# Two GRU recurrences on one core: constant waits on TensorE, and the products of a step in the order r, candidate, z

## What was changed

PE takes the body's count off its semaphores. Where a semaphore is waited for by PE, a product of PE now also subtracts 8 from it once a body (4 for the two halves of `anew_ready`, which is split by the step's parity), through the update that a product carries. Every wait in the loops then compares with a constant, which a product carries itself; `alone()` goes. Only `agated_ready`, `akept_ready` and `logits_copied` stay register waits of PE. Other engines that waited for these semaphores wait for others (the store of h for `z_summed` in place of `h_ready`, the load of attention for `s_ready` in place of `anew_ready`), or for a constant; DVE gets two more waits and one increment (`bodies_begun`) at the first step of each body. In a turn of the first recurrence the products now go r, r of o from x, candidate, z, z of o from x, logit, candidate of o; each wait stands at the product that needs it, so the wait for the other group's r gate no longer stands ahead of the turn, nor that for `logits_copied`. In the second recurrence PE's wait for `axr_summed` moves from ahead of the candidate's kept product to ahead of r's.

The core of the diff (the rest is the counts' start values, the same edits in the waits of ACT, DVE and POOL, and clean-up between the loops):

```diff
+        FIRST = BODY + 1
+        def seen_by_pe(s, g):
+            return s + 2 if g == 0 else (s + 1 if s else FIRST)
+        ANEW = [s // 2 + 1 + s % 2 for s in range(BODY)]
...
             def store_outs(k, b):
-                    sp.wait_ge(h_ready[g], k * BODY + (CHUNK * (b + 1) + 1))
+                        sp.wait_ge(z_summed[g], k * BODY + (CHUNK * (b + 1) + 2))
...
                     load_x(outs_dram, k + 1, b)
-                        sp.wait_ge(anew_ready[g], k * BODY + (CHUNK * (b + 1) + 1))
+                        sp.wait_ge(s_ready[g], k * BODY + (CHUNK * (b + 1) + 1))
...
             def gru_gated(due, s, g):
+                if s == 0:
+                    dve.wait_ge(r_summed[g], due)
+                    dve.sem_inc(bodies_begun, 1)
+                dve.wait_ge(r_ready[g], s + 2)
                 dve.wait_ge(rh_summed[g], due)
-                dve.wait_ge(r_ready[g], due)
...
-                        alone()
-                        pe.wait_ge(prod_ready[g], due)
-                        pe.wait_ge(xr_summed[g], due)
-                        pe.wait_ge(xz_summed[g], due)
-                        pe.wait_ge(r_ready[o], due_o)
-                        pe.wait_ge(h_ready[g], due)
+                        pe.wait_ge(h_ready[g], s + 1)
                         own(r_bank[g][:, 0:GC], GH_R, hs, False, True).then_inc(r_summed[g], 1)
-                        gru_x_r(o, n)
-                        own(z_bank[g][:, 0:GC], GH_Z, hs, False, True).then_inc(z_summed[g], 1)
-                        alone()
-                        pe.wait_ge(zr_ready[o], due_o)
-                        pe.wait_ge(xh_summed[g], due)
+                        pe.wait_ge(r_ready[o], seen_by_pe(s, o))
+                        gru_x_r(o, n, (zr_ready[g], -BODY) if first else (h_ready[g], -BODY) if final else None,
+                                (cand_ready[g][1], -BODY) if first else None)
+                        pe.wait_ge(xh_summed[g], s + 1)
                         own(hid_part(g), GH_H, hs, False, True).then_inc(rh_summed[g], 1)
-                        gru_x_z(o, n)
+                        pe.wait_ge(xz_summed[g], s + 1)
+                        own(z_bank[g][:, 0:GC], GH_Z, hs, False, True).then_inc(z_summed[g], 1)
+                        pe.wait_ge(zr_ready[o], seen_by_pe(s, o))
+                        gru_x_z(o, n, (xz_summed[g], -BODY) if final else None, (xh_summed[g], -BODY) if final else None)
+                        pe.wait_ge(prod_ready[g], s + 1)
+                        if s == 2 and g == 0:
+                            pe.wait_ge(logits_copied, full)
                         mm = logit(i, g, i == BODY - 1)
-                        alone()
-                        pe.wait_ge(cand_ready[o][1], due_o)
-                        last = gru_x_h(o, n)
+                        pe.wait_ge(cand_ready[o][1], seen_by_pe(s, o))
+                        gru_x_h(o, n, (xr_summed[o], n + 1), used, (prod_ready[g], -BODY) if final else None,
+                                (xr_summed[o], -BODY) if final else None)
```

More of the change, by code:

```diff
@@ L529, in own, with from_x @@
                 return last
-            def from_x(dst, w, moving, start):
+            def from_x(dst, w, moving, start, then=None):
                 for half in range(HALVES):
+                    if half == 1 and then:
+                        pe.wait_ge(*then)
                     last = nc.tensor.matmul(dst[lanes(half)], weights[lanes(1 - half), w], moving[lanes(1 - half)],
@@ L687, in _ @@
                 soon = count(0, t0, 1)
+                loads = [count(2, t0 * PAIRS, 32 * (BODIES + 1)), count(3, t0 * PAIRS, 32 * (BODIES + 3))]
                 for s in range(BODY):
@@ L692, in _ @@
                         o, n, due_o = 1 - g, s + g, (due, soon)[g]
[L694 to L701 removed]
+                        first, final = s == 0, s == BODY - 1
```

158 lines of the change are left out of this document (95 added, 63 removed).

## The program it belongs to

```python
# first recurrence, a GRU over the keys (xp = keys @ Wx + b_in)
rec = h @ Wh + b_rec
z = sigmoid(xz + rz); r = sigmoid(xr + rr); hh = relu(xh + r * rh)
h = z * h + (1 - z) * hh                      # outs[t] = h
# attention over time
attn = softmax(einsum('tbu,bu->bt', outs, queries @ W_att.T))
# second recurrence, over outs (xp = outs @ Wx + b), a = attn[t]
rec = h @ Wh
r = sigmoid(xr + rr); c = relu(xc + r * rc)
h = (1 - a) * h + a * c                       # the last h is the output
```

## The kernel as it stood

| | |
|---|---|
| median of 3 runs | 5017.2 us (5017.17 to 5021.21) |
| the profiled execution: its own time | 5020.63 us |
| its span in the trace | 5018.8 us |
| busy | PE 4494.5 us (90%), DVE 4400.3 us (88%), POOL 2719.8 us (54%), ACT 2302.1 us (46%) |
| granted clock of TensorE | 0.997 of full speed (2.4 GHz) |
| DMA | 108 GB/s, 41.4% of the 16 engines |

### One profiled run, no edit

One profiled execution on the slowest core, in us unless ns is written; L12 is line 12 of the kernel. 1 busy time (PEld: TensorE's weight loads), 2 busy tenths in 40 slices (PEclk: granted clock), 3 DMA queues, 4 the chain that ended last, 5 costly groups with the idle time before them and its releaser, 6 DMA issues.

```text
span 5018.8 us, 354200 instructions
## 1 busy us (share of the span) xinstructions
PE 4494.5 (90%) x131196; PEld 3831.3 (76%) x131196; DVE 4400.3 (88%) x24625; ACT 2302.1 (46%) x9363; POOL 2719.8 (54%) x6154
## 2 busy tenths in 40 slices
PE   7888888888888888888888799999999999999999
PEld 6777777777777777777777688888888888888887
DVE  7888888888888888888888799999999999999998
ACT  4555555555555555555555343434434344443443
POOL 5666666666666666666666344444444444444444
PEclk9999999999999999999999899999999999999999
DMA  3333333333333333333333455555555555555554
GB/s 89 101 99 95 101 98 96 101 95 99 101 95 99 101 93 101 101 93 101 99 95 105 114 125 121 121 125 119 124 122 120 124 120 124 122 121 125 119 124 110
DMA packets 169275, 544.13 MB, mean 108 GB/s; under 512 B 31644, under 2 KB 38060, under 8 KB 169260
## 3 DMA queue, kind: packets, MB, share of 16 engines
q1 hardware_dynamic: 169260, 543.93, 41.4%
HBM read 405.24 MB, written 138.56 MB: 108 GB/s over the span
## 4 chain that ended last, share of the span: by engine, by line
PE 88%; issue 9%; ACT 2%; DVE 0%; DMA 0%; ACTq 0%; SPq 0%; DVEq 0%
PE r_bank_b L527 14%; PE r_bank_a L527 14%; PE c_bank_a L527 13%; PE c_bank_b L527 13%; PE z_bank_b L533 7%; PE z_bank_a L533 6%; PE logit_bank L579 5%; PE r_bank_b L533 3%; PE r_bank_a L533 3%; PE z_bank_a L527 2%; PE z_bank_b L527 2%; PE c_bank_b L539 1%; PE c_bank_a L539 1%; ACT logit_rows L328 1%; PE c_bank_b L533 1%
## 5 line engine op out<-in xcount | busy, mean ns | idle before, releaser
L312 POOL TENSOR_TENSOR a_kept<-attn_rest,state 128x128 f32<-128x128 f32 x2048 | 935.1, 457 | 1302.9 <-DVE state L504 1267.8
L295 POOL TENSOR_TENSOR kept<-z_gate,h 128x128 f32<-128x128 f32 x2048 | 932.2, 455 | 991.7 <-ACT z_gate L339 991.7
L285 POOL TENSOR_TENSOR prod<-h,qw 128x128 f32<-128x128 f32 x2050 | 940.1, 459 | 0.0
L533 PE MATMUL r_bank_a<-x,weights 64*64 64x128 f32 x8200 | 879.9, 286 | 5.6 <-DMA bias_w<-bias_part 4.9
L533 PE MATMUL r_bank_b<-x,weights 64*64 64x128 f32 x8192 | 876.4, 285 | 0.0
L579 PE MATMUL logit_bank<-prod,row_sum 64*64 64x128 f32 x8208 | 849.6, 269 | 0.7 <-POOL prod L285 0.7
L533 PE MATMUL z_bank_a<-x,weights 64*64 64x128 f32 x8200 | 845.9, 279 | 2.0 <-issue 2.0
L533 PE MATMUL z_bank_b<-x,weights 64*64 64x128 f32 x8192 | 844.0, 279 | 0.0
L434 DVE SCALAR_TENSOR_TENSOR vec_bank<-vec_bank,z_rest 128x64 f32<-128x64 f32 x4096 | 734.3, 225 | 0.0
L445 DVE TENSOR_TENSOR h<-vec_bank,kept 128x64 f32<-128x64 f32 x4096 | 718.6, 217 | 0.1
L527 PE MATMUL r_bank_a<-h,weights 64*64 64x128 f32 x4096 | 446.4, 287 | 264.6 <-issue 183.6
(11 more groups left out here) (119 smaller groups left out, 19151.7 us busy)
## 6 DMA issues: line engine op xcount, KB each, us to landing
x<-in_keys_t SPq DMA_DIRECT2D x512, 256.0 KB, 3.7
gru_outputs<-h SPq DMA_DIRECT2D x256, 512.0 KB, 3.4
x<-gru_outputs SPq DMA_DIRECT2D x512, 256.0 KB, 3.7
attn<-attention SPq DMA_DIRECT2D x512, 256.0 KB, 4.5
logits<-logit_rows SPq DMA_DIRECT2D x258, 8.0 KB
time_rows<-logits SPq DMA_DIRECT2D x2, 896.0 KB, 6.5
attention<-time_rows SPq DMA_DIRECT2D x2, 896.0 KB, 5.5
weights<-in_weight_columns SPq DMA_DIRECT2D x2, 176.0 KB, 3.9
```

The lines of the kernel that those rows point to most:

```text
L285: nc.gpsimd.tensor_tensor(prod[:, (s - 1) % BODY, gcols(g)], h_at(s - 1)[:, gcols(g)], qw[:, gcols(g)], ALU.mult).then_inc(prod_ready[g], 1)
L295: nc.gpsimd.tensor_tensor(kept[:, g], z_gate[:, g], h_at(s - 1)[:, gcols(g)], ALU.mult).then_inc(kept_ready[g], 1)
L312: nc.gpsimd.tensor_tensor(a_kept[:, s % 2, gcols(g)], attn_rest[:, s % 2, gcols(g)], state[:, (s - 1) % 2, gcols(g)], ALU.mult).then_inc(a ...
L533: last = nc.tensor.matmul(dst[lanes(half)], weights[lanes(1 - half), w], moving[lanes(1 - half)], start=start, stop=False, skip_group_chec ...
```

## Measured

Change in run time: -9.6%.

The changed kernel takes 4533.8 us (median of 4 runs, 4533.0 to 4534.8), beside 5017.2 us before (5015.5 to 5021.2): a ratio of 0.9036, 95% interval 0.902 to 0.9051. The prediction was 4465 us in a range of 4310 to 4660; it is 69 us too low, and the time lies within its likeliest case (4350 to 4570).

A forecast was written before the change was run, and what follows sets the result against it. PE was taken to wait for itself in both recurrences. From 5020.6 us, 390 saved in the first and 164 in the second gave 4467, stated as 4465 us, with 8 in 10 within 4310 to 4660 and likeliest case 4350 to 4570.

The forecast's parts named there:

- The circle through z: First recurrence: way from a group's first product through z, kept and h to its next, 2.25 us, 1.125 a turn.
- r first and candidate second buy nothing that z third does not take back: First recurrence: claim that the new product order gains nothing net, z's products coming 0.21 us later.
- POOL's kept as what ends DVE's wait before h: First recurrence: sign expected in the new profile, DVE waiting at h until POOL's kept ends at 1.71 us.
- The body's end: First recurrence, last turn into next body: h to gated takes 0.80 us and costs 0.48 us a body.
- two waits and an increment ... 0.05 each: DVE at the first recurrence's body end: added instructions at 0.05 us each lengthen h to gated from 0.65 to 0.80.
- The wait for the copy of logits moves behind five products and hides (at most 0.1): First recurrence: PE's wait for the logits copy, most of 0.6 us a body before, costs at most 0.1.
- r_gate at 0.47, done 0.75, gated 0.78: Second recurrence: times in us after the first product, gated 0.03 behind r_gate's end, in a turn of 0.95.
- The loads of attention: Second recurrence: attention transfers land partly too late, 0.15 us a body, nothing to 0.6; binding harder, 4590, chance 0.10.
- Updates on products: Both recurrences: 26 extra updates at 26 ns, 88 us if none hides; as rival 0.055 us each, 4650, chance 0.06.
- Slower by waits that hinder weight loads: Both recurrences: products carrying waits can't have weights loaded ahead, 0.055 to 0.07 us each; no chance given.
- A longer circle through z: Rival, first recurrence: 1.20 to 1.25 us a turn, 4660 us at 1.22; chance 0.12.
- Hidden ends: Rival, body ends of both recurrences: DVE's branch runs ahead and h starts at once, 4245, half of it 4355; chance 0.08.

The follow-up runs named there:

- Experiment 3: Changed kernel, but SP stores a body's logits in the middle of the body, not at its end: 4487.8 us, ratio 0.8945.
- Experiment 8: Changed kernel, but DVE works out the second recurrence's next due value one turn early: 4468.8 us, ratio 0.8908.
- experiment 4: Changed kernel with three more updates a turn in the first recurrence, on a semaphore nobody waits for: 4551.1 us, ratio 0.9071.
- experiment 11: Changed kernel with three more always-met waits a turn in both recurrences, carried by products that had none: 4532.0 us, ratio 0.9024.
- Experiment 10: Changed kernel, but the first recurrence's wait for h is an instruction of its own on PE ahead of the r product: 4593.9 us, ratio 0.9148.
- experiment 6: Changed kernel with two more increments of DVE's spare semaphore behind each DVE wait at a body's start: 4592.4 us, ratio 0.9149.

## Afterwards

### Why the prediction was right, and where it was off

- **What bounded the kernel: right.** PE waited for itself. New order alone, 0.9989; one wait instruction put back on the way to the r product, 60 us; carried waits that are met, nothing.
- **The circle through z is the longest in the first recurrence: right, to 0.003 us a turn.** 1.125 forecast, 2.245 for two turns measured. That it is so close is luck in part: from the product at 1498.67 h starts 1.84 later, not 1.81, and the next product 0.41 behind h, not 0.44. Its "r first and candidate second buy nothing that z third does not take back" was too mild, since the old order is 75 us faster. What I had not seen is that it can hold one group alone, and that the profile's list has no wait for it: "POOL's kept as what ends DVE's wait before h" shows in the distance of two starts alone.
- **The body's end: right in sum** (0.48 forecast; 18.42 - 16 x 1.1225 = 0.46 measured once the logits are out of the way), and that is luck: "two waits and an increment ... 0.05 each" were in the trace one instruction, a wait that also increments, and it took 0.12 us to the next; gated came 0.69 behind h, not 0.80. By the prediction's own working 0.69 would cost 0.37 a body, so 0.09 of what the end costs has another cause, which stays open.
- **The mis-sized term of the first recurrence: "The wait for the copy of logits moves behind five products and hides (at most 0.1)".** PE's wait did. Behind it stood one that the trace of before shows only as a transfer with nobody waiting: the copy's own wait for the last body's store, which a shorter body brings to light. Experiment 3 measured it at 0.35 us a body, 46 us.
- **The mis-sized term of the second: "r_gate at 0.47, done 0.75, gated 0.78".** Gated starts 0.89 behind the product (3501.73 to 3502.62), since the constant wait moved onto a register instruction ahead of it; 0.98 a turn for 0.95, 0.5 us a body. Experiment 8 took that away: 65 us. Two terms went the other way: the body's end cost 0.49 and not 0.55, the loads of attention nothing and not 0.15.
- **The loads of attention: wrong at this pace.** 0.15 us a body was in the sum, and nothing came (9.3 us in all, of which nearly everything is the first load). The transfer landed 3.9 us after its issue in the changed kernel, in the median, and not 4.5 as in the earlier trace rows, and the turn of 0.98 left more room than one of 0.95. At 0.94 (experiment 8) it was there, 10.6 us in 46 waits: the mechanism was right, the size was not. The changed kernel's row beside that of the earlier trace rows:

```profile
attn<-attention SPq DMA_DIRECT2D x512, 256.0 KB, 3.9
```

- **Updates on products:** the 26 ns of the Trainium skill's rule (the section named in experiment 4) are real. The 88 us, which need all 26 updates of a body pair to lie on the circle, are not borne out: 48 extra ones a body cost 17 us. What the 26 cost by themselves no run measured.
- **The rivals.** Slower by waits that hinder weight loads: refuted for met waits by experiment 11, for the others by the result. A longer circle through z: no, 1.1225 a turn. Hidden ends: no, 0.46 us a body.

What stays open: why attention's transfers land sooner in the faster kernel, and what a body's end costs by itself, which the longer body could not show. The change also did two things to PE's waits at once: it made them carried, and it moved most of them behind the first product. Experiment 10 prices the first for one wait; no run kept the waits against registers and only moved them, so how the 483 us divide between the two is not shown, and in the second recurrence no run touched PE's waits by themselves.

### What to carry to other kernels

In this kernel a wait cost by where it was carried, not by being there. On the instruction that needs it, this starts 0.03 (DVE) to 0.04 us (PE) behind the report; through an instruction of its own 0.09 to 0.10 us on DVE and 0.135 on PE; carried and met, it cost nothing. So when a wait on a loop's critical circle has company, see in the built program which of the two the instruction carries, and whether a register instruction has slipped between them; that was worth 65 and 30 us here. When a loop gets shorter, ask of each transfer that nobody waited for when it lands and who reads it next. And where two groups share an engine, look at both: the slower circle of one can set the mean of both, and its wait can be invisible behind the busy time of the instruction ahead.

### What the runs showed that I had not expected

- A loop whose body has 1844 or 2310 instructions on PE is fetched again each time round, one with 924 or 1158 is not: 23.6 MB of instructions and 5.9 us of standstill at the start of each body, 0.9 as the mean granted clock instead of 0.997, a kernel 37% slower (6190 beside 4534 us).
- An extra update on a product delays the report right behind it by 0.026 us, and this does not add up over a turn: 48 of them made a body 0.16 us longer, not 1.25.
- An increment on DVE's sequencer at the loop's start takes about 0.1 us, though the profile gives each 0.021 us of length (one of those that experiment 6 added):

```profile
L445 DVEq EVENT_SEMAPHORE  x256: 21/21/21, 15.6 to 2417.3; - x128
```
